# Attention scores formed by two 64-row tiles of TensorE side by side, each with its half of the keys

## The edit

The keys' layout in `k4` changes: its first 64 rows hold the first half of the keys and its last 64 rows the second half, each with the 32 rows of a head twice, and a new axis of two holds the high and the low part. The scores of a unit are then four matmuls with 64 rows each: for each part (high, low) one on rows 0 to 63 and one on rows 64 to 127. The two of a part go to different halves of the `scores` tile, and the low part accumulates on the high one. `q4`, the bytes that the spreads move and the number of DMA issues stay as they were.

```diff
-        k4 = [sb(f"k4_{g}", [P, HG, N], F32R) for g in range(G)]
+        k4 = [sb(f"k4_{g}", [P, HG, 2, QH], F32R) for g in range(G)]
...
                     if what == "k":
-                        dst = k4[arg[0]][r * 2 * HD:(r + 1) * 2 * HD, j, arg[1] * QH:(arg[1] + 1) * QH]
+
+                        dst = k4[arg[0]][arg[1] * QP:(arg[1] + 1) * QP, j, r, :]
                         src = rows[:, r, :].unsqueeze(1).broadcast_to([HD, 2, QH])
...
-                for n in range(N // QH):
-                    mm = pe.matmul(scores[u % 2][:, n * QH:(n + 1) * QH], q4[half][:, j, qt * P:(qt + 1) * P],
-                                   k4[g][:, j, n * QH:(n + 1) * QH], start=True, stop=True)
+                for part in range(2):
+                    for r in range(2):
+                        rows = slice(r * QP, (r + 1) * QP)
+                        mm = pe.matmul(scores[u % 2][:, r * QH:(r + 1) * QH], q4[half][rows, j, qt * P:(qt + 1) * P],
+                                       k4[g][rows, j, part, :], start=(part == 0), stop=(part == 1))
                 mm.then_inc(scores_ready, 1)
```

## What the kernel has to compute

```python
# x: (8, 1024, 256); adj: (1024, 1024) of 0 and 1; 8 heads of 32
h = jnp.maximum(_layernorm(x, axis=-1), 0.0)
q = (h @ Wq + bq).reshape(b, n, H, HD)   # k and v likewise
scores = jnp.einsum('bqhd,bkhd->bhqk', q, k) / jnp.sqrt(jnp.float32(HD))
scores = scores + (1.0 - adj)[None, None, :, :] * -1000000000.0
attn = jax.nn.softmax(scores, axis=-1)
out = jnp.einsum('bhqk,bkhd->bqhd', attn, v).reshape(b, n, d)
x = x + (out @ Wo + bo)
```

## Baseline

| | |
|---|---|
| time, median of 3 runs | 1291.12 us (1291.04 to 1291.58) |
| the profiled execution's own time | 1290.98 us |
| span of the profiled execution | 1289.2 us |
| granted TensorE clock, mean | 0.988 of full speed |
| TensorE matmul busy | 1217.3 us (94%) |
| TensorE weight load busy | 672.0 us (52%) |
| VectorE busy | 1074.5 us (83%) |
| ScalarE busy | 1035.8 us (80%) |
| GpSimd busy | 713.8 us (55%) |

### One profiled run, no edit

How to read it: one execution, slowest core, us unless ns; L and a number is a source line. 1 busy time by engine, 2 the same in 40 slices (tenths; PEclk the granted TensorE clock), 3 DMA queues, 4 the chain that set the end, 5 groups by cost and what they waited for, 6 DMA issues and landing times.

```text
span 1289.2 us, 36935 instructions
## 1 busy us (share of the span) xinstructions
PE 1217.3 (94%) x12672; PEld 672.0 (52%) x12672; DVE 1074.5 (83%) x2346; ACT 1035.8 (80%) x1793; POOL 713.8 (55%) x651
## 2 busy tenths in 40 slices
PE   6799999999899998999989999899998999999987
PEld 4445555555455554555545555455554555555544
DVE  5798888988789887998879978799787997888885
ACT  3788788888788886888878888788887888887885
POOL 3667455664547644576455754557445674454543
PEclk9899999999999998999999999999999999999999
DMA  7441224313143131432315222243123322224101
GB/s 227 150 107 34 67 67 107 92 35 87 48 108 91 46 88 36 113 86 60 75 39 133 79 51 75 57 111 91 34 75 89 100 71 54 63 64 111 42 2 50
DMA packets 70338, 100.34 MB, mean 78 GB/s; under 512 B 10496, under 2 KB 36352, under 8 KB 70144
## 3 DMA queue, kind: packets, MB, share of 16 engines
q1 hardware_dynamic: 70144, 97.82, 29.0%
HBM read 22.28 MB, written 8.39 MB: 24 GB/s over the span
## 4 chain that ended last, share of the span: by engine, by line
PE 88%; DVE 6%; issue 4%; SPq 1%; DMA 1%; DVEq 0%; ACT 0%; ACTq 0%
PE block_t L397 24%; PE scores L385 21%; PE parts L413 20%; PE prep L337 10%; PE prep L344 5%; PE prep L361 5%; DVE ring L533 3%; PE prep L350 2%; DVE probs_t L547 2%; SPq L234 1%; PE prep L331 1%; DMA k<-ring 0%; PE block_t L361 0%; PE block_t L337 0%; DVE rowmin L533 0%
## 5 line engine op out<-in xcount | busy, mean ns | idle before, releaser
L690 POOL TENSOR_SCALAR ring<-ring,rowinv 128x1024 f32<-128x1024 f32 x512 | 574.6, 1124 | 541.0 <-DVE rowinv L539 528.5
L533 DVE CUSTOM_DVE_ANT_0 ring<-scores,mask 128x1024 f32<-128x1024 f32 x512 | 625.1, 1221 | 178.1 <-PE scores L385 168.3
L626 ACT ACTIVATE ring<-ring,rowmin 128x1024 f32<-128x1024 f32 x512 | 590.0, 1152 | 92.9 <-DVE rowmin L533 81.9
L385 PE MATMUL scores<-k,q 128*128 128x512 f32 x1024 | 417.4, 489 | 21.4 <-issue 18.0
L397 PEld LDWEIGHTS block_t<-ident,ring 64*128 64x128 f32 x8192 | 303.2, 140 | 232.2 <-issue 232.2
L635 ACT COPY probs_t<-block_t 128x512 f32<-128x512 f32 x512 | 300.0, 586 | 135.3 <-PE block_t L397 134.5
L397 PE MATMUL block_t<-ident,ring 64*128 64x64 f32 x8192 | 367.1, 229 | 36.0 <-DVE probs_t L547 29.3
L547 DVE COPY probs_t<-block_t 128x512 f32<-128x512 f32 x512 | 351.2, 686 | 3.9 <-PE block_t L397 3.8
L385 PEld LDWEIGHTS scores<-k,q 128*128 128x128 f32 x1024 | 169.4, 191 | 268.3 <-DVE rowmin L533 140.9
L413 PE MATMUL parts<-probs_t,v 128*32 128x512 f32 x2048 | 276.5, 613 | 0.8 <-DVE probs_t L547 0.8
L626 ACT ACTIVATION_READ_ACCUMULATOR ring<-ring,rowmin 128x1 f32 x512 | 96.2, 188 | 0.0
(11 more groups left out here) (55 smaller groups left out, 426.8 us busy)
## 6 DMA issues: line engine op xcount, KB each, us to landing
q<-split SPq DMA_DIRECT2D x248, 128.0 KB, 2.7
k<-split SPq DMA_DIRECT2D x240, 128.0 KB, 2.7
xh<-in_x_dram SPq DMA_DIRECT2D x32, 256.0 KB, 4.1
res<-in_x_dram SPq DMA_DIRECT2D x32, 256.0 KB, 3.0
out_dram<-res SPq DMA_DIRECT2D x32, 256.0 KB, 2.1
mask<-in_adj_dram SPq DMA_DIRECT2D x8, 512.0 KB, 6.8
k<-ring SPq DMA_DIRECT2D x16, 128.0 KB, 2.8
q<-ring SPq DMA_DIRECT2D x8, 128.0 KB, 2.8
```

The lines of the kernel that those rows point to most:

```text
L385: mm = pe.matmul(scores[u % 2][:, n * QH:(n + 1) * QH], q4[half][:, j, qt * P:(qt + 1) * P], k4[g][:, j, n * QH:(n + 1) * QH], start=True, ...
L533: dve.tensor_tensor_reduce(ring[:, slot, :], scores[u % 2][:, :], mask[:, half * QT + qt, :], 1.0, 3.4e38, ALU.add, ALU.min, rowmin[:, slo ...
L626: act.activation(ring[:, slot, :], ring[:, slot, :], ACT.Exp, bias=rowmin[:, slot:slot + 1], scale=-1.0, accum_out=rowsum[:, slot:slot + 1 ...
L690: pool.tensor_scalar(ring[:, slot, :], ring[:, slot, :], rowinv[:, slot:slot + 1], 1.0, ALU.mult, ALU.mult).then_inc(probs_ready, 1)
```

## Expected

The prediction took TensorE's order of work, 88% of the chain of waits, to set the end. Division changes saved 50 us, less 20 us for the late second tile: about 30 us off, 1262 us, range 1228 to 1305 us.

## Timing with the edit

New time over old: 1.0191, so slower.

The kernel with the change takes 1315.47 us (median of 4 runs, 1314.40 to 1318.42), against 1291.19 us (1291.04 to 1291.58) before: a ratio of 1.0191, 95% interval 1.0174 to 1.0209, so 24 us slower. The profiled execution took 1314.40 us, with a span of 1312.6 us. The granted TensorE clock averages 0.988 of full speed, as before.

A forecast was written before the change was run, and what follows sets the result against it.

The forecast's parts named there:

- the return: Between scores and transposes: each change of division taken away gives back 0.21 us, 240 in all, 50 us.
- the path: Chain of waits, 88% TensorE's: TensorE's order of work sets the end, and a unit's gain or loss counts 512 times.
- the row halves stream at once: Scores: if both row halves stream at once, four matmuls of 64 rows last as long as two of 128.
- the price of entering the scores through a change of division: Scores after a full-array projection 0.46 us, after 32-column products 0.67 us: 0.21 us for one change of division.
- the same price for the change of division between scores and transposes: Between scores and transposes: assumed to cost the same 0.21 us, inside the transposes' 0.64 to 0.68 us.
- TensorE's order alone sets the end: Where the change acts: TensorE's order of work sets the end, its share of the chain of waits being 88%.
- may take a part of it back: VectorE, 6% of the chain, may take back part of the gain; no size given.
- 20 us for a second tile that starts late: Scores: the second row tile starts about one weight load behind the first, 0.04 us, 512 times 20 us.
- The rival named for the slower side: Scores: four small loads don't hide or halves overlap only partly, 0.1 us net loss per unit, 1342 us; slower 0.26.

## Afterwards

### Why the forecast was wrong

The prediction was 1262 us, some 30 us faster; the kernel took 1315.47 us, 24 us slower than 1291.19.

**The main cause.** The change put a change of the array's division (full array, 64-row tiles or 32-column tiles) in front of the scores wherever a full-array projection stands ahead of them, and this costs 0.20 us a unit (mean time to the last scores matmul 1.156 before, 1.359 us after, 266 units). The one it took away, between scores and transposes, came back as only 0.11 us in those units and 0.04 us behind column-tiled work, mainly because the transposes then wait for another engine: their first weight load starts within 0.08 us of the end of VectorE's copy of the block before, out of the bank that they write, in 78% of the units, 43% before. With half of that copy left out in both kernels the change turned from 24 us slower to 10 us faster (1258.40 against 1268.60 us). The steps of the forecast that failed are thus the return, booked at 0.21 us for each change of division taken away, and the path, taken to be TensorE's alone.

**Right: the row halves stream at once.** Four matmuls last as long as two (0.66 and 0.67 us behind the same work).

**Right: the price of entering the scores through a change of division.** The forecast took 0.21 us from two entries of the chain, and 0.20 us is what the units behind projections paid. With the small matmuls only behind full-array work the kernel took 1320.76 us, worse than with all of them; with the small matmuls only where no full-array work stands ahead it took 1287.30 us, slightly faster than the 1289.60 of before. So a cost common to all small matmuls isn't the cause. How the price divides into its parts (the forecast spoke of the first weight load laid open) no run shows.

**Wrong: the same price for the change of division between scores and transposes.** The forecast assumed 0.21 us "inside their 0.64 to 0.68 us", without a row for it, let the 288 units behind projections cancel by that, and booked about 50 us for the others. With half of VectorE's copy gone the return is 0.15 us a unit behind projections and 0.14 us behind column-tiled work. That is near the whole of it: before the change the copy then seldom holds the transposes (8% of the units), and with the change their first matmul starts a median of 0.57 us after the scores' start whether their load came right behind the copy (70% of the units) or not. So leaving the scores was cheaper than entering them even then. With the whole copy the return was 0.11 and 0.04 us. The units behind projections therefore lost 0.095 us each instead of cancelling, 25 us in all, those behind column-tiled work gave 8 us instead of some 44, and those behind nothing but transposes gave nothing. The lower price alone doesn't turn the sign: as an estimate, with 0.20 us paid and 0.15 us returned, the 266 measured units behind projections would lose 13 us and the 211 behind column-tiled work gain 32 us. The wait for VectorE turns it.

**Wrong: TensorE's order alone sets the end, and VectorE, a small share, "may take a part of it back".** The chain of waits is TensorE's for 88%, which the forecast read as TensorE's path being the only long one, and VectorE's for 6%, read as its weight. But VectorE's path (scores, mask and minimum 1.22 us, copy 0.69 us, then the next transposes) runs beside TensorE's and was nearly as long: half its copy less made the kernel before 21 us faster (1289.60 to 1268.60) and the kernel with the change 57 us (1315.47 to 1258.40). Saving time on one of two near-equal paths exposed the other. It also shows in the run with the small matmuls only where no full-array work stands ahead: there the time behind the scores fell by 0.12 us in the units behind column-tiled work, and rose by 0.06 us in those behind projections, whose own matmuls were as before.

**Wrong: 20 us for a second tile that starts late.** The forecast put the lag at 0.04 us a unit; the second row half's matmul started 0.003 us behind the first's, and the four matmuls behind column-tiled work took no longer than the two. This error pulled the forecast toward the measured side.

The rival named for the slower side was small loads that don't hide (1342 us). That isn't what happened: the loads are as long as before (186 and 190 ns), and the two runs that split the units by their place rule out a cost in every unit.

The Trainium skill's page "TensorEngine Tiling (Array Packing)", section Key Properties, says that changing the tiling mode, not just the tile, drains the engine. The traces agree: scores after full-array work take 0.46 us in the same division and 0.66 us in another. The Trainium skill's page "TensorE: Matmul & The Clock Gate", Part 3, says that weight loads overlap matmuls in flight only where the row group differs. The traces don't bear that out as it stands: before the change the second full-array load of the scores ran from 642.28 to 642.47 us, between the starts of two full-array matmuls (642.17 and 642.51 us), and with the change and half a copy the transposes' loads started at 652.42 us, as the second pair of scores matmuls began to stream through both row halves. What this case shows beside it is that a load went ahead of the running scores only once its semaphores were in: with half a copy it started 0.34 us after the scores' start where the copy had ended long before, and with the whole copy 0.07 us after the copy's end. What remains open is how the 0.20 us of the entry divide into drain and exposed load, and why leaving the scores costs less; neither was tried.

### What to carry to other kernels

Count a tiling change by its neighbours on the engine: matching the work behind it is worth nothing if the work ahead then no longer matches, and the two ends of a block needn't have the same price. Before booking a saving in front of an instruction, look in the timeline for what else that instruction waits for and how long ago it came; if another engine's result arrives within a tenth of a microsecond of the start, the saving may end there, and a run with that engine's work shortened tells. A small share in the chain of waits says which path ended last, not how much shorter the next one is.

### What the runs showed of the hardware

The scores' weight load took as long with 64 rows as with 128 (186 and 190 ns, both of 128 columns). Matmuls on the two row halves started 0.003 us apart, and four of them took what two full-array ones took (0.66 and 0.67 us). Entering the scores through a change of division cost 0.20 us, leaving them into the transposes 0.14 to 0.15 us. In an unchanged division, weight loads for transposes on 64-row tiles started 0.23 us before the first of those transposes while 64-row scores were still streaming (loads at 652.42 us, transposes at 652.65 us); behind full-array scores the load and the first transpose started together (645.47 us).
